# Last merge level of a blocked triangular inverse: second products of two groups issued in turn with first products of two others

**Profiler page.** How to read it: one execution, slowest core, us unless ns; L and a number is a source line. 1 busy time by engine, 2 the same in 40 slices (tenths; PEclk the granted TensorE clock), 3 DMA queues, 4 the chain that set the end, 5 groups by cost and what they waited for, 6 DMA issues and landing times.

```text
span 1369.2 us, 26165 instructions
## 1 busy us (share of the span) xinstructions
PE 1202.0 (88%) x9720; PEld 913.6 (67%) x9720; DVE 994.7 (73%) x2385; ACT 716.1 (52%) x1632; POOL 388.1 (28%) x424
## 2 busy tenths in 40 slices
PE   5679898989898998989898989898989897948995
PEld 3348686867676776868685858686868676835553
DVE  5867787878878777777777777777778776364445
ACT  2556556565657565665665656566565754321110
POOL 2313242333333232423242423232423313230000
PEclk9869999999999999999999999999999999787998
DMA  2330202112121202020303030202112111300100
GB/s 57 85 78 9 69 18 46 41 22 65 16 71 17 66 16 68 17 70 9 78 9 78 9 77 10 70 17 63 24 35 53 16 24 19 92 1 0 46 23 31
DMA packets 173293, 55.30 MB, mean 40 GB/s; under 512 B 108304, under 2 KB 173072, under 8 KB 173168
## 3 DMA queue, kind: packets, MB, share of 16 engines
q1 hardware_dynamic: 173168, 53.62, 16.7%
HBM read 46.11 MB, written 7.47 MB: 39 GB/s over the span
## 4 chain that ended last, share of the span: by engine, by line
PE 58%; DVE 35%; issue 2%; ACT 2%; POOL 1%; SPq 1%; DMA 0%; POOLq 0%; DVEq 0%; ACTq 0%
DVE yqk L1141 10%; PE bank L598 9%; PE bank L609 8%; DVE yv L1141 6%; PE bank L656 5%; PE bank L819 5%; DVE prod L1196 5%; PE bank L642 5%; PE bank L672 4%; PE bank L718 3%; PE bank L686 3%; PE bank L695 3%; PE bank L581 2%; DVE ublk L1199 2%; PE bank L584 2%; PE bank L569 2%
## 5 line engine op out<-in xcount | busy, mean ns | idle before, releaser
L425 POOL TENSOR_TENSOR dec<-dec,below 128x1024 f32<-128x1024 f32 x32 | 75.0, 2366 | 343.7 <-DMA dec<-decay_rows 343.7
L1141 DVE SCALAR_TENSOR_TENSOR yv<-bank,convT,yv 128x511 f32<-128x511 f32 (+2 forms) x192 | 140.2, 744 | 39.3 <-ACT yv L865 34.8
L457 POOL TENSOR_TENSOR Xm<-Xm,gz 128x512 f32<-128x512 f32 x64 | 82.8, 1294 | 289.5 <-DVE Xm L1276 194.7
L1141 DVE SCALAR_TENSOR_TENSOR yqk<-bank,convT,yqk 128x511 f32<-128x511 f32 (+2 forms) x192 | 141.8, 747 | 6.5 <-ACT yqk L865 2.0
L718 PE MATMUL bank<-Wo,xT 128*128 128x256 f32 x512 | 137.1, 417 | 0.9 <-ACT xT L961 0.9
L598 PE MATMUL bank<-xnT,Wqk 128*128 128x512 f32 x256 | 119.5, 601 | 8.7 <-DVE yv L1141 8.7
L598 PE MATMUL bank<-xnT,Wv 128*128 128x512 f32 x256 | 124.6, 622 | 2.5 <-DVE attn L1177 2.2
L609 PE MATMUL bank<-Wz,xnT 128*128 128x256 f32 x512 | 122.5, 383 | 0.0
L718 PEld LDWEIGHTS bank<-Wo,xT 128*128 128x128 f32 x512 | 106.3, 216 | 22.5 <-issue 7.8
L629 PE MATMUL bank<-ident,yv 128*128 128x128 f32 x256 | 54.8, 354 | 73.9 <-DVE yqk L1141 73.9
L865 ACT ACTIVATE yv<-bank,convT 128x512 f32<-128x512 f32 x64 | 43.9, 687 | 126.3 <-PE bank L598 126.3
(11 more groups left out here) (178 smaller groups left out, 2557.5 us busy)
## 6 DMA issues: line engine op xcount, KB each, us to landing
dec<-decay_rows SPq DMA_DIRECT2D x32, 512.0 KB, 6.4
Wqk<-L_attn_W_qkvz_dram SPq DMA_DIRECT2D x16, 256.0 KB, 7.9
Wv<-L_attn_W_qkvz_dram SPq DMA_DIRECT2D x16, 256.0 KB, 2.8
Wz<-L_attn_W_qkvz_dram SPq DMA_DIRECT2D x16, 256.0 KB, 3.0
Wo<-L_attn_W_out_dram SPq DMA_DIRECT2D x16, 256.0 KB, 3.2
raw_blocks<-nmat SPq DMA_DIRECT2D x128, 16.0 KB, 1.7
nblk<-raw_blocks SPq DMA_DIRECT2D x16, 128.0 KB, 2.0
inv_blocks<-tblk SPq DMA_DIRECT2D x16, 128.0 KB, 1.7
```

Source lines behind the costliest of these rows:

```text
L425: po.tensor_tensor(rows, rows, below[:].unsqueeze(1).to_broadcast([P, M // 2, P]), ALU.add).then_inc(s["masked"], 1)
L457: po.tensor_tensor(by_chunk(core, c), by_chunk(core, c), by_chunk(gz, c), ALU.mult).then_inc(s["x_gated"], 1)
L1141: t = d.scalar_tensor_tensor(y_[:, back:], ring_a[j % 4][:, 0:S - back], tap_of(TAPS - 1 - back, h, j), y_[:, back:], ALU.mult, ALU.add)
```

**Timings so far.**

| | before |
|---|---|
| time, median of 3 runs | 1372.68 us (1368.58 to 1373.21) |
| profiled execution: time, span | 1370.93 us, 1369.2 us |
| TensorE busy (matmul) | 1202.0 us, 88% of the span |
| VectorE busy | 994.7 us, 73% |
| ScalarE busy | 716.1 us, 52% |
| GpSimd busy | 388.1 us, 28% |
| chain that ended last | PE 58%, DVE 35% |

**Reference program.**

```python
M = -jnp.tril(jnp.einsum('bhnik,bhnjk->bhnij', k_beta, k) * decay, k=-1)
T = solve_triangular(eye - M, jnp.broadcast_to(eye, M.shape), lower=True)
v_new = jnp.einsum('bhnij,bhnjd->bhnid', T, v_beta)
...
def step(state, inp):
    attn = jnp.where(lower_incl, jnp.einsum('bhik,bhjk->bhij', q_i, k_i) * dm_i, 0.0)
    vn = v_i - jnp.einsum('bhik,bhkv->bhiv', kcd_i, state)
    out = inter + jnp.einsum('bhij,bhjv->bhiv', attn, vn)
    state = state * jnp.exp(g_last)[..., None, None] + jnp.einsum('bhck,bhcv->bhkv', k_decayed, vn)
    return (state, out)
```

**Patch.** The four x64 groups and the four u128 groups are issued by a new function, `last_level`. Two x64 groups come first; after one Gram job, x64 group 2 is issued in turn, product by product, with u128 group 0, and x64 group 3 with u128 group 1; after the other Gram job come u128 groups 2 and 3 alone. The jobs of ring B are renumbered in that order, and ScalarE's copies follow it. The wait of `decayed` for the last x64 group stays, under its new number.

```diff
--- before.py
+++ after.py
@@ -33,7 +33,16 @@
 
 RECUR, OUTPUT, JOBS_B = 20, 50, 56
 
-STEP_AT = {"x16": 0, "u32": 4, "x32": 8, "u64": 10, "x64": 12, "u128": 16}
+STEP_AT = {"x16": 0, "u32": 4, "x32": 8, "u64": 10}
+
+LAST_AT = {("x64", 0): 12, ("x64", 1): 13, ("x64", 2): 14, ("u128", 0): 15, ("x64", 3): 16, ("u128", 1): 17,
+           ("u128", 2): 18, ("u128", 3): 19}
+
+
+def step_job(step, g):
+
+    return LAST_AT[step, g] if step in ("x64", "u128") else STEP_AT[step] + g
+
 
 S_G, S_NEG, S_EG, S_EGL, S_BK, NSC = 0, 1, 2, 3, 4, 5
 
@@ -555,10 +564,6 @@
                     pe.wait_ge(s["t1_ready"], n * 2 + g + 1)
                 if step == "u64":
                     drained_from_b(pe, n, STEP_AT["x32"] + g)
-                if step == "x64":
-                    pe.wait_ge(s["t2_ready"], n * 2 + g // 2 + 1)
-                if step == "u128":
-                    drained_from_b(pe, n, STEP_AT["x64"] + g)
                 free_b(pe, n, j)
                 many = 8 if step in ("x32", "u64") else 4
                 for i in range(many):
@@ -577,13 +582,30 @@
                         elif step == "u64":
                             mm = pe.matmul(out_[low, i * 32:(i + 1) * 32], Xm[high, m, 0:32], U1[high, m, 32:64],
                                            start=True, stop=True)
-                    if step == "x64":
-                        mm = pe.matmul(out_[64:P, i * 64:(i + 1) * 64], nmat[0:64, m, 64:P], T1[0:64, m],
+                mm.then_inc(s["filled_b"], 1)
+
+            def last_level(n, lower, upper_):
+
+                jx, ju = (None if g is None else step_job(step, g) for step, g in (("x64", lower), ("u128", upper_)))
+                if lower is not None:
+                    pe.wait_ge(s["t2_ready"], n * 2 + lower // 2 + 1)
+                    free_b(pe, n, jx)
+                if upper_ is not None:
+                    drained_from_b(pe, n, step_job("x64", upper_))
+                    free_b(pe, n, ju)
+                for i in range(4):
+                    if lower is not None:
+                        m = 4 * lower + i
+                        mx = pe.matmul(ring_b[jx % 4][64:P, i * 64:(i + 1) * 64], nmat[0:64, m, 64:P], T1[0:64, m],
                                        start=True, stop=True)
-                    elif step == "u128":
-                        mm = pe.matmul(out_[0:64, i * 64:(i + 1) * 64], Xm[64:P, m, 0:64], U1[64:P, m],
+                        if i == 3:
+                            mx.then_inc(s["filled_b"], 1)
+                    if upper_ is not None:
+                        m = 4 * upper_ + i
+                        mu = pe.matmul(ring_b[ju % 4][0:64, i * 64:(i + 1) * 64], Xm[64:P, m, 0:64], U1[64:P, m],
                                        start=True, stop=True)
-                mm.then_inc(s["filled_b"], 1)
+                        if i == 3:
+                            mu.then_inc(s["filled_b"], 1)
 
             def proj(h, j):
 
@@ -666,7 +688,7 @@
                         drained_from_b(pe, n, RJ["state", c])
                     elif b == 0:
                         pe.wait_ge(s["corner_step"], n * 2 + 2)
-                    drained_from_b(pe, n, STEP_AT["u128"] + u // 2)
+                    drained_from_b(pe, n, step_job("u128", u // 2))
                     for r in range(R):
                         rhs = w_[:, b, r] if c else v[:, u * R + r]
                         mm = pe.matmul(ring_b[j % 4][:, r * D:(r + 1) * D], U2[:, u * R + r], rhs,
@@ -745,12 +767,16 @@
                     qk_by_token(h, 3)
                     gram(h, 0)
                     gram(h, 1)
-                merge("x64")
+                last_level(n, 0, None)
+                last_level(n, 1, None)
                 if more:
                     gram(h, 2)
-                merge("u128")
+                last_level(n, 2, 0)
+                last_level(n, 3, 1)
                 if more:
                     gram(h, 3)
+                last_level(n, None, 2)
+                last_level(n, None, 3)
                 z = [lambda g=g: z_by_token(n, g) for g in range(4)]
                 qk = [lambda j=j: proj(n + 2, j) for j in range(4)] if most else []
                 recur(n, 0, parity, z[0:2])
@@ -907,9 +933,9 @@
                     t = a.activation(dec2[:, h % 2, m], dec2[:, h % 2, m], ACT.Exp, bias=scal[:, S_G, m // R, at:at + 1])
                 t.then_inc(s["exp_done"], 1)
 
-            def merge(n, step):
-                for g in range(2 if step in ("x32", "u64") else 4):
-                    j = STEP_AT[step] + g
+            def merge(n, step, only=None):
+                for g in range(2 if step in ("x32", "u64") else 4) if only is None else (only,):
+                    j = step_job(step, g)
                     filled_b(a, n, j)
                     four, eight = slice(4 * g, 4 * g + 4), slice(8 * g, 8 * g + 8)
                     wide = ring_b[j % 4][:, 0:256].rearrange("p (m i) -> p m i", m=4)
@@ -977,8 +1003,8 @@
                 if more:
                     square(h, 2)
                     square(h, 3)
-                merge(n, "x64")
-                merge(n, "u128")
+                for step, g in LAST_AT:
+                    merge(n, step, g)
                 recur(n, 0)
                 if more:
                     silu(h, 4)
@@ -1169,7 +1195,7 @@
                     d.wait_ge(s["exp_done"], h * 4 + g + 1)
                     filled_a(d, h, GRAM, g)
                     if h and g == 0:
-                        filled_b(d, h - 1, STEP_AT["x64"] + 3)
+                        filled_b(d, h - 1, step_job("x64", 3))
                     kk = ring_a[g][:].rearrange("p (u x i) -> p u x i", x=2, i=P)
                     for which, dst in ((1, nmat), (0, attn[h % 2])):
                         for i in range(2):
```

**Predicted.** TensorE was taken to set the pace from the Gram products to the recurrence's end. Its 1.00 us a head was lost behind `decayed`, and the update's 0.3 us delay in 15 heads added 4 us: 1377 us, range 1368 to 1385 us.

**Outcome.** New time over old: 1.0164, so slower.

| | before | after |
|---|---|---|
| time, median | 1372.49 us (1368.58 to 1373.21, 4 runs) | 1394.0 us (1390.35 to 1397.7, 4 runs) |
| profiled execution: time, span | 1370.93 us, 1369.2 us | 1397.7 us, 1395.9 us |
| TensorE busy | 1202.0 us, 88% | 1211.4 us, 87% |
| VectorE busy | 994.7 us, 73% | 990.1 us, 71% |

The kernel became slower: the ratio is 1.0164, with a 95% interval of 1.0129 to 1.0198. That is 21.5 us, and 1394.0 lies outside the stated range.

The account below looks back on a forecast made before the run.

Parts of the forecast that it names:

- Products on different halves run side by side, so a mixed pair takes 0.50 us: On TensorE, x64 and u128 products on different row and output-partition halves overlap: each mixed pair takes 0.50 us instead of 1.00.
- TensorE is rid of 1.00 us a head: The two mixed pairs of x64 and u128 groups save TensorE 1.00 us a head, 16 us in all.
- `decayed` starts 1.06 us later and this swallows the gain: VectorE's `decayed` waits for the last x64 group, now ending 1.06 us later, so TensorE's gain does not reach the end.
- The update ends some 0.3 us later, 4 us in all: The state update, behind vd, ends at about 622.05 instead of 621.78: some 0.3 us later in 15 heads, 4 us.
- The rest of the recurrence follows, bound by TensorE: Behind the state update, the remaining recurrence is paced by TensorE and follows the update's shift of some 0.3 us.
- The strongest way to slower: VectorE comes late at the following chunks, 1388 us: `nmat` blocks leave for inversion 1.06 us later, VectorE lags at following chunks, 1.06 us a head lost; slower: chance 0.28.

**Why the prediction was wrong.**

The main cause: VectorE's `decayed` waits for the last x64 group, which the change moves behind a Gram job and among two groups of u128. It starts 1.20 us later in each of the 15 heads that have a next one (3.41 us after the head's first x64 product for 2.21), and the state update, which needs what VectorE makes next (vd), ends 0.77 us later, although TensorE had got 0.59 us ahead. This wait is 11.6 of the 25.2 us by which the 15 heads are longer; the other 13.6 us follow from it, as more of the work later in the head falls under TensorE's half clock. With `decayed` held back nearly as long (3.27 us) in the kernel before, with TensorE's order untouched, that kernel took 1387.85 us against 1371.25; in the changed kernel, with each group waiting for its own x64 group only, the loss was gone (1368.45 us).

Point by point:

- **Products on different halves run side by side, so a mixed pair takes 0.50 us.** Right, and nearly in size: two pairs took 1.12 us on the chain (625.96 to 627.08), where four groups one by one took 2.00. The Trainium skill says so too: on its page "TensorEngine Tiling (Array Packing)", under "Key Properties", different tiles can load weights and multiply in parallel. The trace agrees, with 32 records in 1.12 us.
- **TensorE is rid of 1.00 us a head.** Too much: the local products came 0.59 us earlier (8.07 for 8.66 us). Two groups alone took 1.07 us where half of four in a row is 1.00, at the front and again at the end; the two pairs took 1.12 for 1.00, and the solve, now straight behind u128, took 1.16 us for 1.05. That is 0.37 of the missing 0.41 us.
- **`decayed` starts 1.06 us later and this swallows the gain.** Right in kind and nearly in size: the last x64 product ended 1.21 us later on the timeline (3.29 us after the first for 2.08), and `decayed` started 1.20 us later.
- **The update ends some 0.3 us later, 4 us in all.** This is the first step that failed: it ended 0.77 us later, 11.6 us over 15 heads. It was to start 9.95 us after the first x64 product and started at 10.25. Of the missing 0.30 us, 0.14 is the later start of `decayed`; the rest is the way from VectorE to TensorE, which the sum put at 0.40 us from the start of vd and which took 0.56: the chain shows the first vd until 633.87, 0.43 us after its start, and another 0.14 us of issue. The update itself then took 1.10 us where the sum left 0.90. With TensorE's clock held at full speed by extra products in the gaps ahead of the transposes of v in both kernels, the heads that kept it were 0.77 us apart (70.96 and 70.19 us).
- **The rest of the recurrence follows, bound by TensorE.** This is the second step that failed, by a term that was missing: what the shift costs at TensorE's low clock. 40 us later TensorE waits for VectorE in short gaps, and its granted clock falls there to 0.50, the 1.2 of the two levels of 1.2 and 2.4 GHz. In windows of one microsecond it is low from 45.9 to 52.7 us after the first x64 product before, and after from 46.2 to 56.5 in one head and 47.4 to 54.2 in the next. What counts is how much of it lies on full work, behind the last transposes of v (49.63 before, 50.39 after): 3.1 us before, 6.1 and 3.8 after. At half speed half of that is lost: 1.5 and 0.35 us more than before. The heads were 2.26 and 1.13 us longer, which is 0.77 and these. Worked out so, each of heads 0 to 13 comes out within 0.03 us of its measured length. And where the extra products held the clock, a head of the kernel before was 1.49 us shorter (70.19 us for 71.68), about half of its 3.1. In the profiled execution the 15 heads are 25.2 us longer in all, 11.6 by the wait and the other 13.6 by the clock. The Trainium skill has this pattern on the page "TensorE: Matmul & The Clock Gate", section "HAM oscillation — how this bites in real kernels": a kernel that idles again and again in its loop (there for DMAs, here for VectorE) pays for the change of clock each time round. The trace agrees: the output product behind the gaps is slow in every one of heads 0 to 13, before and after, and with the gaps filled it took 1.73 us for 2.75.
- **The strongest way to slower: VectorE comes late at the following chunks, 1388 us.** The time came out near it, but by another way, so that was luck. The following chunks were not late again: the 0.77 us of the first chunk were still 0.78 us at VectorE's first operation after the last state products, 20 us later. The 1.06 us a head assumed there was not lost to VectorE; 0.77 was, and the clock added the rest.

What stays open is why the low stretch was 10.2 us long in every other head after the change, from head 3 on, and 6.8 in the others; no run tests that. The split between wait and clock is that of the profiled executions, and that of the changed kernel was the longest of its four. There the whole loss is 26.7 us of span: besides the 25.2 us of the heads, 3.1 us more lie ahead of the first head's x64, in code that the change doesn't touch, and 1.6 us come back behind the last head's x64. x64 began at 108.05 us before and 111.17 after, and at 110.34 in the kernel before with only the wait of `decayed` split by groups, so the 3.1 us are not put down to the change.

**What to carry to other kernels.**

Before moving a group of products, look up who waits for its last one, for a buffer as well as for data: here a wait for "all groups read" was free only as long as the groups stood together, and it could be split by groups, as each write replaces only what one group has read. A chain that shows one engine only says that the others are not late now; an engine that starts 0.14 us after the release, as `decayed` did before, has no slack, and a delay goes through it. Where TensorE idles once in every round, work out the price of a shift at the granted clock of the stage behind as well.

**What the runs showed of the hardware that was not expected.**

A gain ahead of an idle stage can vanish in TensorE's clock to the last hundredth. With the wait split by groups, the last transposes of v came 0.49 us earlier than in the kernel before (49.14 for 49.63 us), and the head was just as long, 71.68 us: the clock was at half until 53.2 us after the first x64 product for 52.7, and 4.0 us of full work fell under it for 3.1. Both kernels began with longer heads (72.37 and 71.89 us) and settled at this length; why at just this one, no run shows.

Filling an idle stage moved the low clock rather than ending it. With ten extra products in each head's gaps ahead of the transposes of v, whose result nobody reads, it stayed at full speed there, but in nine heads of the kernel before it fell in the next idle stage, where TensorE waits for the conv of v, and the Gram jobs behind it took 3.08 us for 1.93. The kernel gained 7 us of 1371.
